# Five changes of order in the turn of a fused embedding, attention and expert kernel

**Trace summary.** How to read it: one execution, slowest core, us unless ns; L and a number is a source line. 1 busy time by engine, 2 the same in 40 slices (tenths; PEclk the granted TensorE clock), 3 DMA queues, 4 the chain that set the end, 5 groups by cost and what they waited for, 6 DMA issues and landing times.

```text
span 692.9 us, 19220 instructions
## 1 busy us (share of the span) xinstructions
PE 637.5 (92%) x5077; PEld 429.7 (62%) x5077; DVE 548.6 (79%) x1953; ACT 435.2 (63%) x1385; POOL 341.2 (49%) x440
## 2 busy tenths in 40 slices
PE   1582997989999999999999999999999999999997
PEld 0471764456666666666666666666666666666634
DVE  4998888975678888888887888888887888887664
ACT  6990997013566666666666666666666666666682
POOL 2000000933366566555666666655566656655563
PEclk9999999999999999999999999999999999999999
DMA  6200000001434444444444454444444434444454
GB/s 209 105 0 0 2 0 1 12 36 53 94 93 101 100 99 100 99 102 116 110 110 109 108 116 119 102 99 99 99 99 99 99 99 100 100 99 101 93 105 96
DMA packets 61327, 60.41 MB, mean 87 GB/s; under 512 B 21828, under 2 KB 56756, under 8 KB 60788
## 3 DMA queue, kind: packets, MB, share of 16 engines
q1 hardware_dynamic: 58868, 59.34, 35.8%
q10 hardware_dynamic: 2240, 0.73, 0.4%
q0 software_dynamic: 192, 0.01, 0.0%
HBM read 55.18 MB, written 4.89 MB: 87 GB/s over the span
## 4 chain that ended last, share of the span: by engine, by line
PE 72%; DVE 11%; ACT 8%; issue 5%; DMA 2%; ACTq 1%; POOL 0%; SPq 0%; DVEq 0%; POOLq 0%
PE bank L1561 15%; PE bank L1431 13%; PE bank L1549 7%; PE bank L1550 6%; PE bank L1492 5%; PE bank L1512 4%; PE bank L1453 4%; PE bank L1466 3%; ACT skill_rows L634 3%; PE bank L1470 2%; PE bank L1326 2%; PE bank L1442 2%; PE bank L1337 2%; ACT x_p L622 2%; PE bank L1521 2%
## 5 line engine op out<-in xcount | busy, mean ns | idle before, releaser
L634 ACT ACTIVATE skill_rows<-bank,b1T,w_scale 128x512 f32<-128x512 f32 x256 | 194.3, 776 | 57.7 <-PE bank L1550 53.4
L1561 PE MATMUL bank<-skill_rows,w_sb 128*64 128x256 f32 x928 | 116.4, 382 | 0.0
L469 POOL TENSOR_TENSOR feat_parts<-skill_rows 128x512 f32<-128x512 f32 x62 | 78.9, 1272 | 73.5 <-DVE feat_parts L1031 67.8
L1431 PE MATMUL bank<-feat_parts 128*128 128x256 f32 (+1 forms) x512 | 104.2, 337 | 1.9 <-DVE feat_parts L1031 0.9
L1561 PEld LDWEIGHTS bank<-skill_rows,w_sb 128*64 128x64 f32 x928 | 63.1, 137 | 37.4 <-issue 11.0
L1431 PEld LDWEIGHTS bank<-feat_parts 128*128 128x128 f32 x512 | 77.3, 190 | 12.4 <-DVE feat_parts L1037 6.2
L1053 DVE SCALAR_TENSOR_TENSOR feat_parts<-bank,feat_parts 128x256 f32<-128x256 f32 x128 | 45.3, 417 | 46.2 <-PE bank L1492 46.2
L1031 DVE TENSOR_TENSOR_SCAN feat_parts<-same,feat_parts 128x512 f32<-128x512 f32 x62 | 74.3, 1237 | 0.0
L657 ACT ACTIVATE bank<-bank 128x64 f32<-128x64 f32 x128 | 26.6, 220 | 50.9 <-PE bank L1521 50.9
L597 ACT ACTIVATE feat_parts<-bank 128x128 f32<-128x128 f32 x64 | 17.6, 275 | 61.2 <-DVE feat_parts L1037 61.2
L1124 DVE SCALAR_TENSOR_TENSOR skill_rows<-bank,b2T,skill_rows 128x256 f32<-128x256 f32 x120 | 50.8, 473 | 3.6 <-PE bank L1561 2.5
(11 more groups left out here) (278 smaller groups left out, 1494.7 us busy)
## 6 DMA issues: line engine op xcount, KB each, us to landing
skill_rows<-w_d SPq DMA_DIRECT2D x32, 512.0 KB, 6.1
same<-factor_d SPq DMA_DIRECT2D x31, 512.0 KB, 5.2
feat_parts<-w_d SPq DMA_DIRECT2D x30, 512.0 KB, 6.1
skill_rows<-skill_row_d SPq DMA_DIRECT2D x4, 1024.0 KB, 8.0
out<-o_sb SPq DMA_DIRECT2D x28, 128.0 KB, 4.9
feat_parts<-w_d SPq DMA_DIRECT2D x4, 256.0 KB, 4.9
w_sb<-in_L_ffn_W ACTq DMA_DIRECT2D x2, 256.0 KB
w_d<-wT SPq DMA_DIRECT2D x32, 16.0 KB, 1.4
```

Source lines behind the costliest of these rows:

```text
L469: pool.tensor_tensor(half[:, n, :], tm[:, 2 * n, :], tm[:, 2 * n + 1, :], ALU.add).then_inc(po_half, 1)
L634: act.activation(hid[:, e, :], banks[e % len(banks)][:, :], ACT.Gelu, bias=b1T[:, e:e + 1], scale=w1_scale[:, e:e + 1]).then_inc(ac_gelu, 1)
L1431: last = pe.matmul(n_bank[sc % 2][:, 0:SPAN[sc]], xs[:, k, sc * P:(sc + 1) * P], xs[:, k, sc * P:sc * P + SPAN[sc]], start=(k == 0), stop= ...
L1561: last = pe.matmul(z_bank[q % 2][n * D:(n + 1) * D, at:at + S // 2], w2_sb[:, e, :], hid[:, e, n * (S // 2):(n + 1) * (S // 2)], start=Tru ...
```

**Starting point.**

| | us |
|---|---|
| median of three runs | 693.77 |
| the profiled execution | 694.66 |
| its span in the profile | 692.9 |
| TensorE matmul busy | 637.5 (92%) |
| VectorE busy | 548.6 (79%) |
| ScalarE busy | 435.2 (63%) |
| GpSimd busy | 341.2 (49%) |
| one steady turn | 16.4 |
| TensorE busy in the turn from 411.3 to 427.7 us | 16.34 |
| VectorE, ScalarE, GpSimd busy in that turn | 13.49, 10.72, 9.95 |

**Reference program.**

```python
# attention, one step of the scan over the tokens
x_update = relu(v_prev @ Dx.T)
x_t = 0.97 * x_state + x_update
x_t = x_t / maximum(sum(abs(x_t)), 1e-12)
a_star = einsum('bdn,bn->bd', rho, x_t)
y_t = relu(ln(a_star) @ Dy.T) * relu(x_t)
v_star = ln(y_t @ E.T)
rho_t = 0.97 * rho + ln(v_prev)[:, :, None] * x_t[:, None, :]
# experts
logits = einsum('bsd,de->bse', xn, Wr) + br
top_vals, top_idx = top_k(logits, 2)
w = softmax(top_vals)
for e in range(8):
    h = gelu(einsum('bsd,dh->bsh', xn, W1[e]) + b1[e])
    y = y + (einsum('bsh,hd->bsd', h, W2[e]) + b2[e]) * w_full[..., e, None]
# joined
h = tok(x, ...)
h = h + attn(layernorm(h), ...)
h = h + experts(layernorm(h), ...)
```

**Change tried.** Five places in the order of four engines change; no operation is added, removed or resized. On GpSimd the weighted input of the next sequence goes ahead of the addition of the mean. On ScalarE the squares of the residual go ahead of the router's tanh, and the high half of the centred input goes ahead of the fifth gelu (number 4). On VectorE the second diagonal goes ahead of the residual, and the second weighing goes ahead of the two gates. On TensorE the second half of the pre-activations goes behind the first layer of expert 6.

```diff
@@ GpSimd
                 if res:
                     centred_low(i - 1)
-                    mean_back(i - 1)
                 if ahead:
                     weighted_input(i + 1)
+                if res:
+                    mean_back(i - 1)
@@ ScalarE
                 if mlp:
                     gelu(k, 3)
+                if res:
+                    h_square(r)
                 if rt:
                     tanh(t)
-                if res:
-                    h_square(r)
                 if att:
                     attn_T(i)
                     attn_square(i)
+                if res:
+                    centred_high(r)
                 if mlp:
                     gelu(k, 4)
-                if res:
-                    centred_high(r)
                 if rt:
                     weights_T(t)
@@ VectorE
                 if att:
                     diagonal(i, 0)
+                    diagonal(i, 1)
                 if res:
                     residual(r)
-                if att:
-                    diagonal(i, 1)
                 if rt:
                     logit_sum(t, m)
                     logit_bias(t, m)
@@ VectorE
                 if mlp:
                     weigh(k, 0, 1 - side)
+                    weigh(k, 1, 1 - side)
                 if att:
                     gate(i, 0)
                     gate(i, 1)
-                if mlp:
-                    weigh(k, 1, 1 - side)
-                if att:
                     z_eps(i)
@@ TensorE
                 if ahead:
                     update(i + 1, 0)
-                    update(i + 1, 1)
                 if mlp:
                     hidden(k, 6, 1 - side)
+                if ahead:
+                    update(i + 1, 1)
```

**Outcome.** The edit saved 1.2% of the run time.

The changed kernel takes 685.92 us (median of four runs, 685.34 to 686.74) against 693.46 (692.97 to 695.46): the ratio is 0.9882, 95% interval 0.9865 to 0.9899. It is faster by 7.5 us.

The account below looks back on a forecast made before the run. TensorE was taken to set the time, busy 16.34 of 16.40 us in steady turns. About 0.2 us saved in each of 29 turns gives 5.8 us, hence 688.0 us, range 684.8 to 693.5.

Parts of the forecast that it names:

- The sum: Total forecast gain: 29 turns with experts times about 0.2 us is 5.8 us.
- The main cause: ScalarE, steady turn: the high part (0.41 us) moves ahead of gelu 4, so gelu 5 can end 0.4 us earlier.
- The term that was mis-sized: TensorE before layer 7: collects 0.15 to 0.25 us of gelu 5's earlier end, before its own work limits it.
- The diagonal's place is off the path: VectorE: the second diagonal's new place was held to be off the path, with no gain counted.
- The cost on VectorE: Tanh behind four squares makes VectorE's routing weights 1.0 us later; gates end at 407.1 or 407.2 instead of 406.7.
- The scans end near 411.0, as before: VectorE: with the weighing behind the gates gone, scans end near 411.0, still in time for the scores.
- The strongest way to slower: Late gates hold the pre-activations and layer 6: 0.3 us more in each of 29 turns, 702 us; slower 0.13.
- VectorE's small operations under GpSimd's power: These now run beside GpSimd's power; in the drain the same two took 0.23 and 0.22 us, unhindered.

**Why the prediction was right, and where it was off.**

The forecast was 688.0 us, range 684.8 to 693.5, faster; measured were 685.92 against 693.46. Direction and range held. The sum was small: 5.8 us were forecast and 7.5 measured. In the two profiled executions the turns, from the end of the first to the end of the last, took 504.5 and 495.5 us, so there the change is worth 9.0. In what follows "the turns" are this sum, which what comes ahead of them and behind them does not touch. The main cause is that TensorE no longer waits, once in each of 29 turns, for a copy on ScalarE: 0.25 us a turn.

- **The main cause was named.** Before the change TensorE waited once a turn for ScalarE, which made the high half of the centred input, a copy of 0.41 us, between gelu 4 and gelu 5. With that copy ahead of gelu 4 alone, the kernel took 688.51 us against 693.25, ratio 0.9928. With the whole change but the copy put back behind gelu 4, it took 691.30 us, and the chain of waits again ran through the copy. So this place is worth 4.7 us by itself and 5.4 us beside the others, of 7.5 in all; by the turns 4.5 and 7.2, of 9.0. The copy fits where it was expected: it starts as its input comes, 401.15 us in the trace after, and gelu 4 follows at 401.67.
- **The term that was mis-sized: 0.15 to 0.25 us a turn, taken as 0.2.** This was what TensorE would collect from the copy's new place. The stretch of the chain from the attention's second product to the first product of its output fell from 4.27 to 4.02 us, the upper end. The whole turn fell by 0.3, from 16.44 to 16.13: the other 0.06 or so came from the diagonal, which the sum had at nothing. 29 times 0.3 is 8.7 us, 2.9 over the sum; the medians show 1.7 of it.
- **"The diagonal's place is off the path" failed.** The second diagonal, a product on VectorE that empties the bank of TensorE's fourth score, stood behind the residual, which waits for GpSimd's power. In the kernel before this cost 0.04 to 0.08 us a turn, visible in the chain as 1.45 or 1.49 us for the last two scores, against 1.41. Once the high half had moved, TensorE ran ahead and the wait grew: 1.53 to 1.58 us with that move alone. The diagonal beside it gave the kernel 684.92 us and 1.41 again. With the diagonal put back into the whole change it took 687.16 us, 1.2 over it, and the turns took 498.3 us, 2.8 over it. The gain of the first move was partly given back a few instructions later, and the second move kept it.
- **The cost on VectorE was harmless, and smaller than counted.** Tanh, measured from the start of the attention's second product, came 0.85 us later, not 1.0, and the gates ended 0.24 us later, where the forecast had 0.4 to 0.5. The squares themselves came earlier. Before, VectorE's bias addition (L1078) stood for 1.23 us beside GpSimd's addition, the third diagonal stood behind it, and ScalarE's copy of its block waited 1.48 us ahead of gelu 2. After, the bias addition takes 0.19 us where it starts at 394.68 with GpSimd's (394.67), and that copy waits 0.45. With the second diagonal put back into the whole change the addition took 1.20 us again.
- **"The scans end near 411.0, as before" failed, and it was in the kernel's favour.** The forecast's own terms did not give it: gates that end 0.4 to 0.5 us later, with 0.87 us of weighing gone from behind them, leave the scans about 0.4 us earlier. They end 0.34 us ahead of the turn's transposes (406.30 to 406.64), against 0.05 before (411.09 to 411.14). Without the diagonal's move the earlier scans are worth 1.9 us: 688.51 with the high half alone, 686.62 with the weighing ahead of the gates too. Beside the diagonal's move it adds nothing to the turn, 16.15 us in both.
- **The strongest way to slower did not come, and was not tested by itself.** It was that late gates would hold the pre-activations and layer 6 behind them. In the whole change the gates start 0.25 us later, and the second pre-activations stand behind layer 6; the stretch takes 4.02 us, all of it on TensorE. With the pre-activations in their old order and tanh ahead of the squares TensorE does wait for the gates, and the stretch takes 4.04 us. But there the gates start 1.10 us after the attention's second product, no later than in the kernel before (1.09). What the late gates would cost with the old order of TensorE stays open.
- **VectorE's small operations under GpSimd's power** took 0.21 to 0.23 us, as the same two did in the drain of the kernel before (0.23 and 0.22), which the forecast went by.

**What to carry to other kernels.**

When one wait is taken off the busiest engine's path, read the same stretch and the next ones again. What had just been in time is now late, and a move that looked worthless before may be what keeps the gain. In an in-order list, look at what stands behind an instruction that waits for a slow partner: here one small product behind a residual that waited for GpSimd. Compare kernels by their steady turn as well as by their time, since the beginning and the end of an execution can vary by more than a small move is worth.

**What the runs showed of the hardware that was not expected.**

A VectorE addition with both inputs in SBUF can stand for as long as a GpSimd addition runs: the router's bias addition of 32 columns took 1.23 us beside one that ran from 415.31 to 416.57 in the kernel before. These are the two rows, and behind them the same two of the kernel after:

```profile
415.31 1.26 POOL L473 TENSOR_TENSOR feat_parts<-feat_parts 128x512 f32<-128x512 f32 x1
415.39 1.23 DVE L1078 TENSOR_TENSOR lg<-lg,br_sb 128x32 f32<-128x32 f32 x1
```

```profile
394.67 1.32 POOL L473 TENSOR_TENSOR feat_parts<-feat_parts 128x512 f32<-128x512 f32 x1
394.68 0.19 DVE L1079 TENSOR_TENSOR lg<-lg,br_sb 128x32 f32<-128x32 f32 x1
```

There both begin within 0.01 us, and VectorE's takes 0.19. That can go the other way: in an earlier turn of the kernel after both begin at 200.98, and VectorE's takes 1.31. The Trainium skill, "SBUF — State Buffer", section "Who interferes with whom", says that a VectorE instruction with two SBUF inputs contends with a GpSimd instruction that reads SBUF. For GpSimd's additions the traces here agree, by that 1.23 us.

GpSimd's power did not do this. These rows are from the timeline of the kernel after:

```profile
399.18 1.08 POOL L450 TENSOR_TENSOR h_scale<-h_var,power 128x4 f32<-128x4 f32 x1
...
399.41 0.21 DVE L1116 TENSOR_TENSOR w_flat<-pick 128x32 f32<-128x32 f32 x1
```

VectorE's addition with two SBUF inputs lies wholly within a power that also reads SBUF, and takes 0.21 us, no more than the 0.21 or 0.22 of the kernel before, where no power runs beside it. The Trainium skill, "SBUF — State Buffer", section "SBUF: two separate sides", has whichever of two such instructions starts first hold the shared ports for the whole instruction. By that this addition would have ended after 400.26, and would have pushed the gates back; the measurement decides.

The second finding is the store of the routing weights in the drain. The read of the same 16 KB could be issued 1.4 us after the store in six of the profiled executions and 3.7 us after it in two, each of another kernel with the same drain. The two with the long form took about 1.7 us more behind their last turn (35.0 and 34.9 against 33.2 to 33.3). What makes it long stays open.
